# One-tensor-input forms of VectorE's key-half maximum, rounded reciprocal and one-column statistics in a four-layer attention kernel

## What was changed

The maximum over key halves becomes a reduction over the last axis of `mx_half`, a single tensor, where it was an elementwise maximum of two views of it. Six one-column steps that multiplied a tensor by a scalar column and added a second tensor become a multiply and an add with two scalar columns. The rounded part of the reciprocals is computed by a second reciprocal from `zt` where it was copied from the first reciprocal's result, so that the semaphore wait between them is gone. Steps, order and all other instructions are the same.

```diff
--- before.py
+++ after.py
@@ -1764,9 +1764,8 @@
                 dve.bn_aggr(g_mv[:, :], g_bn[:, :, :].rearrange("p a s -> p (a s)"))\
                    .then_inc(sem.g_dve, 1)
                 dve.wait_ge(sem.g_dve, b.at(PER.g_dve, 2))
-                dve.scalar_tensor_tensor(out=g_mv[:, 1:2], in0=g_mv[:, 0:1],
-                                         scalar=g_mv[:, 0:1], in1=g_mv[:, 1:2],
-                                         op0=ALU.mult, op1=ALU.add).then_inc(sem.g_stat, 1)
+                dve.tensor_scalar(g_mv[:, 1:2], g_mv[:, 0:1], g_mv[:, 0:1], g_mv[:, 1:2],
+                                  ALU.mult, ALU.add).then_inc(sem.g_stat, 1)
 
             def g_var(b):
                 dve.wait_ge(sem.g_sum, b.at(PER.g_sum, 1))
@@ -1774,9 +1773,8 @@
                 dve.tensor_scalar(g_gs[:, :], P_CHAIN[:, 0:2], -1.0, None, ALU.mult)\
                    .then_inc(sem.chain, 1)
                 dve.wait_ge(sem.chain, chain_left("g_var", b))
-                dve.scalar_tensor_tensor(out=g_ve[:, 0:1], in0=g_gs[:, 0:1],
-                                         scalar=g_gs[:, 0:1], in1=g_gs[:, 1:2],
-                                         op0=ALU.mult, op1=ALU.add).then_inc(sem.g_dve, 1)
+                dve.tensor_scalar(g_ve[:, 0:1], g_gs[:, 0:1], g_gs[:, 0:1], g_gs[:, 1:2],
+                                  ALU.mult, ALU.add).then_inc(sem.g_dve, 1)
                 dve.wait_ge(sem.g_dve, b.at(PER.g_dve, 3))
                 dve.tensor_scalar(g_ve[:, 1:2], g_ve[:, 0:1], -1.0, EPS, ALU.mult, ALU.add)\
                    .then_inc(sem.g_veps, 1)
@@ -1786,9 +1784,8 @@
                 dve.tensor_scalar(g_ac[:, 0:1], g_rs[:, :], col("gamma0"), None, ALU.mult)\
                    .then_inc(s_scale[0], 1)
                 dve.wait_ge(s_scale[0], b.at(1, 1))
-                dve.scalar_tensor_tensor(out=g_ac[:, 1:2], in0=g_gs[:, 0:1],
-                                         scalar=g_ac[:, 0:1], in1=col("beta0"),
-                                         op0=ALU.mult, op1=ALU.add).then_inc(sem.g_ac, 1)
+                dve.tensor_scalar(g_ac[:, 1:2], g_gs[:, 0:1], g_ac[:, 0:1], col("beta0"),
+                                  ALU.mult, ALU.add).then_inc(sem.g_ac, 1)
 
             def p_stat(b):
                 x = x1[b.parity]
@@ -1799,18 +1796,16 @@
                 dve.bn_aggr(p_mv[:, :], p_bn[:, :, :].rearrange("p a s -> p (a s)"))\
                    .then_inc(sem.p_dve, 1)
                 dve.wait_ge(sem.p_dve, b.at(PER.p_dve, 2))
-                dve.scalar_tensor_tensor(out=p_mv[:, 1:2], in0=p_mv[:, 0:1],
-                                         scalar=p_mv[:, 0:1], in1=p_mv[:, 1:2],
-                                         op0=ALU.mult, op1=ALU.add).then_inc(sem.p_stat, 1)
+                dve.tensor_scalar(p_mv[:, 1:2], p_mv[:, 0:1], p_mv[:, 0:1], p_mv[:, 1:2],
+                                  ALU.mult, ALU.add).then_inc(sem.p_stat, 1)
 
             def p_var(b):
                 dve.wait_ge(sem.p_sum, b.at(PER.p_sum, 1))
                 dve.tensor_scalar(p_gs[:, :], P_CHAIN[:, 0:2], -1.0, None, ALU.mult)\
                    .then_inc(sem.chain, 1)
                 dve.wait_ge(sem.chain, chain_left("p_var", b))
-                dve.scalar_tensor_tensor(out=p_ve[:, 0:1], in0=p_gs[:, 0:1],
-                                         scalar=p_gs[:, 0:1], in1=p_gs[:, 1:2],
-                                         op0=ALU.mult, op1=ALU.add).then_inc(sem.p_dve, 1)
+                dve.tensor_scalar(p_ve[:, 0:1], p_gs[:, 0:1], p_gs[:, 0:1], p_gs[:, 1:2],
+                                  ALU.mult, ALU.add).then_inc(sem.p_dve, 1)
                 dve.wait_ge(sem.p_dve, b.at(PER.p_dve, 3))
                 dve.tensor_scalar(p_ve[:, 1:2], p_ve[:, 0:1], -1.0, EPS, ALU.mult, ALU.add)\
                    .then_inc(sem.p_veps, 1)
@@ -1820,9 +1815,8 @@
                 dve.tensor_scalar(p_ac[:, 0:1], p_rs[:, :], col("gamma1"), None, ALU.mult)\
                    .then_inc(s_scale[1], 1)
                 dve.wait_ge(s_scale[1], b.at(1, 1))
-                dve.scalar_tensor_tensor(out=p_ac[:, 1:2], in0=p_gs[:, 0:1],
-                                         scalar=p_ac[:, 0:1], in1=col("beta1"),
-                                         op0=ALU.mult, op1=ALU.add).then_inc(sem.p_ac, 1)
+                dve.tensor_scalar(p_ac[:, 1:2], p_gs[:, 0:1], p_ac[:, 0:1], col("beta1"),
+                                  ALU.mult, ALU.add).then_inc(sem.p_ac, 1)
 
             def i_stat(b):
                 dve.wait_ge(sem.chain, chain_left("o_residual", b, 1))
@@ -1864,9 +1858,8 @@
                     after(dve, (sem.m_t, b.shift(-1), PER.m_t, r + 3))
                 g, h = r // 2, r % 2
                 two = mx_half[:, 2 * g:2 * g + 2, :, T // 2 * h:T // 2 * (h + 1), :]
-                dve.tensor_tensor(mx1[:, h, 32 * h:32 * h + 2 * T].rearrange("p (a e t) -> p a e t", e=2, a=2),
-                                  two[:, :, :, :, 0], two[:, :, :, :, 1], ALU.max)\
-                   .then_inc(sem.m_both, 1)
+                dve.reduce_max(mx1[:, h, 32 * h:32 * h + 2 * T].rearrange("p (a t) -> p a t", a=4),
+                               two.rearrange("p a e t k -> p (a e) t k"), AX.X).then_inc(sem.m_both, 1)
 
             def m_neg(b, r):
                 dve.wait_ge(sem.m_t, b.at(PER.m_t, r + 1))
@@ -1937,9 +1930,9 @@
             def o_recip(b, g):
                 dve.wait_ge(sem.o_z, b.at(PER.o_z, (g + 1) * 16))
                 dve.reciprocal(rz[:, g, :], zt[:, g, :]).then_inc(sem.o_dve, 1)
-                dve.wait_ge(sem.o_dve, b.at(PER.o_dve, 2 * g + 1))
                 after(dve, (sem.o_row, b.shift(-1), PER.o_row, (g + 1) * 32))
-                dve.tensor_copy(rz2[:, g, 0, :], rz[:, g, :]).then_inc(sem.o_dve, 1)
+                with nc.allow_low_precision(reason="rounded part of a split"):
+                    dve.reciprocal(rz2[:, g, 0, :], zt[:, g, :]).then_inc(sem.o_dve, 1)
                 dve.wait_ge(sem.o_dve, b.at(PER.o_dve, 2 * g + 2))
                 dve.tensor_tensor(rz2[:, g, 1, :], rz[:, g, :], f32(rz2[:, g, 0, :]),
                                   ALU.subtract).then_inc(sem.o_r, 1)
```

## The computation

```python
def layer0(x):                                    # layer 2 is alike, with an instance norm
    xn = group_norm(x, 8) * gamma + beta          # mean and variance of each group
    q, k, v = h @ Wq.T + bq, h @ Wk.T + bk, h @ Wv.T + bv      # h: xn as tokens
    attn = softmax(q @ k.T * C ** -0.5)
    return (attn @ v) @ Wp.T + bp + xn
def layer1(x):
    t = group_norm(x, 32) * gn_w + gn_b
    q, k, v = split_heads(t @ wq.T + bq, t @ wk.T + bk, t @ wv.T + bv)   # 8 heads of 16
    o = softmax(q @ k.T) @ v                      # per head, 1024 x 1024
    return o @ wp.T + bp + x
def layer3(x):
    Qn, Kn = l2_norm(Q), l2_norm(K)
    return gamma * (V.sum(-1) + Qn @ (Kn @ V.T)) / (N + Qn @ (Kn.sum(-1) + 1e-6))
```

## The kernel as it stood

| | before |
|---|---|
| median time | 6065.79 us (6059.42 to 6068.79) |
| the profiled execution's own time | 6072.29 us |
| its span | 6070.5 us |
| TensorE matmul busy | 5654.3 us (93%) |
| VectorE busy | 4776.8 us (79%) |
| ScalarE busy | 4113.2 us (68%) |
| GpSimd busy | 3465.6 us (57%) |
| mean granted TensorE clock | 0.981 |

### Profiler output for the unedited kernel

How to read it: one execution, slowest core, us unless ns; L and a number is a source line. 1 busy time by engine, 2 the same in 40 slices (tenths; PEclk the granted TensorE clock), 3 DMA queues, 4 the chain that set the end, 5 groups by cost and what they waited for, 6 DMA issues and landing times. The chain is left out here.

```text
span 6070.5 us, 83467 instructions
## 1 busy us (share of the span) xinstructions
PE 5654.3 (93%) x29330; PEld 2722.6 (45%) x29330; DVE 4776.8 (79%) x5813; ACT 4113.2 (68%) x5700; POOL 3465.6 (57%) x2742
## 2 busy tenths in 40 slices
PE   5899999999999999999999999999999999999986
PEld 3344444444444444444444444444444444444433
DVE  3778878888878888878888888888888888888862
ACT  3566677676677676677676677776677776677663
POOL 4355566555666555666555666555665555666533
PEclk7999999999999999999999999999999999999997
DMA  1011111111111111111111111111111111111100
GB/s 39 19 30 28 38 29 25 35 36 28 38 29 25 36 36 28 38 29 25 35 36 28 38 29 25 36 36 28 38 29 25 35 36 28 38 29 25 34 22 12
DMA packets 150720, 186.92 MB, mean 31 GB/s; under 512 B 45472, under 2 KB 113312, under 8 KB 150304
## 3 DMA queue, kind: packets, MB, share of 16 engines
q1 hardware_dynamic: 150304, 181.60, 13.4%
HBM read 17.93 MB, written 16.78 MB: 6 GB/s over the span
## 5 line engine op out<-in xcount | busy, mean ns | idle before, releaser
L1854 DVE TENSOR_REDUCE mx_half<-p_max 128x2 f32<-128x1024 f32 x2048 | 2500.2, 1221 | 569.7 <-PE p_max L2054 560.8
L1717 ACT ACTIVATE p<-p_head 128x1024 f32<-128x1024 f32 x2048 | 2092.7, 1022 | 1059.5 <-PE p_head L2054 835.1
L1581 POOL TENSOR_TENSOR fsum<-fsum,fp 128x512 f32<-128x512 f32 x768 | 999.3, 1301 | 922.9 <-ACT fp L1694 922.6
L1560 POOL TENSOR_TENSOR fp_lo<-fp,fp_hi 128x512 fp32r<-128x512 f32 x1024 | 1319.7, 1290 | 336.1 <-ACT fp L1694 336.1
L2054 PE MATMUL p_max<-ks,qs 63*128 63x512 f32 x4096 | 1013.4, 491 | 163.0 <-DVE mx_half L1854 97.1
L2054 PE MATMUL p_acc<-p,v 128*17 128x512 f32 x8192 | 1075.5, 602 | 0.7 <-ACT p L1717 0.6
L1692 ACT ACTIVATE fp_hi<-fp 128x512 fp32r<-128x512 f32 x1024 | 644.8, 630 | 475.2 <-DVE fp L1908 272.7
L2054 PE MATMUL p_head<-qs,ks 64*128 64x512 f32 x4096 | 914.2, 442 | 27.2 <-ACT p L1717 9.5
L2054 PEld LDWEIGHTS p_max<-ks,qs 63*128 63x128 f32 x4096 | 386.0, 185 | 1146.3 <-DVE mx_half L1854 829.1
L1694 ACT ACTIVATE fp<-fp 128x512 f32<-128x512 f32 x1024 | 632.0, 617 | 0.0
L2054 PEld LDWEIGHTS p_head<-qs,ks 64*128 64x128 f32 x4096 | 388.3, 186 | 497.2 <-ACT p L1717 346.0
(11 more groups left out here) (185 smaller groups left out, 8381.4 us busy)
## 6 DMA issues: line engine op xcount, KB each, us to landing
fsum<-f_rz SPq DMA_DIRECT2D x512, 64.0 KB, 2.2
qs<-cq_hi SPq DMA_DIRECT2D x128, 256.0 KB, 4.7
ks<-ck_hi SPq DMA_DIRECT2D x128, 256.0 KB, 4.5
x_in<-x_dram SPq DMA_DIRECT2D x32, 512.0 KB, 3.4
qs<-cq_lo SPq DMA_DIRECT2D x64, 256.0 KB, 4.5
ks<-ck_lo SPq DMA_DIRECT2D x64, 256.0 KB, 5.2
out_dram<-x SPq DMA_DIRECT2D x32, 512.0 KB, 2.7
o<-o SPq DMA_DIRECT2D x256, 32.0 KB, 2.0
```

The lines of the kernel that those rows point to most:

```text
L1560: pool.tensor_tensor(fp_lo[u % 2][:, :], fp[u % 2][:, :], f32(fp_hi[u % 2][:, :]), ALU.subtract).then_inc(f.plo, 1)
L1581: pool.tensor_tensor(dst, dst, fp[u % 2][:, :], ALU.add).then_inc(f.sum, 1)
L1717: act.activation(p1[slot][:, 2 * pr:2 * pr + 2, :], P_HEAD[:, :].rearrange("p (e n) -> p e n", e=2), ACT.Exp, scale=float(DH) ** -0.5).the ...
L1854: dve.reduce_max(mx_half[:, pr, :, t, kh], P_MAX[:, :].rearrange("p (e n) -> p e n", e=2), AX.X)\
```

## A guess before measuring

The prediction saw a fixed-order pipeline bound by TensorE and VectorE handing one maximum tile to and fro; of 114 us less VectorE time a third, some 38 us, would reach the end: 6028 us, between 5985 and 6070.

## Timing with the edit

The edit saved 1.3% of the run time.

| | before | after |
|---|---|---|
| median time | 6066.44 us (4 runs, 6059.42 to 6068.79) | 5987.47 us (4 runs, 5985.14 to 5992.32) |
| ratio, 95% interval | | 0.9866 [0.9854, 0.9879] |
| the profiled execution's own time | 6072.29 us | 5992.32 us |
| VectorE busy | 4776.8 us | 4661.9 us |
| mean granted TensorE clock | 0.981 | 0.985 |

The account below looks back on a forecast made before the run.

Parts of the forecast that it names:

- the sum: VectorE time expected to go: key-half maximum 63 us, p_mv 29, g_ve 14, second reciprocal for cast 8; together 114 us.
- the share that reaches the end: Part of VectorE's saved 114 us expected to shorten the kernel, put from two waits at a third, some 38 us.
- The other side: VectorE's one-input forms still wait for GpSimd, reciprocal lengthens VectorE, other waits absorb gains: costs 15 us, 6081 us; slower 0.09.

## Afterwards

### Why the direction was right and the size was half of the truth

**Right: long instructions were waits for GpSimd.** The prediction said that the rewritten steps lose waiting, not work. They did: the maximum over key halves went from 87.3 us (682 ns on average, up to 1303) to 23.7 us (175 to 191 ns), the one-column step on p_mv from 35.7 to 8.7 us, that on g_ve from 21.4 to 8.7 us. In the trace before, p_mv started at 3122.78 us, just behind a GpSimd operation that ran from 3122.71 to 3123.99 us, and ended at 3124.01 us; after, it takes 0.27 us while the same operation runs. The Trainium skill, "SBUF — State Buffer", section "Who interferes with whom", says that a VectorE instruction with two SBUF inputs contends with a GpSimd instruction that reads SBUF, and that a tensor reduction on this chip never contends; its section "Summary: rules for kernel authors" adds that the second one to issue fully blocks until the first finishes. The traces agree, with 1.23 us against 0.27 us for p_mv, and 191 ns as the longest of 128 reductions.

**Right in total, not in its terms: VectorE's time.** 114 us of busy time were forecast to go and 114.9 us went (4776.8 to 4661.9 us). The agreement is luck: the subtraction behind the rounded reciprocal, not rewritten, fell from 43.2 to 28.3 us and was not in the sum; the second reciprocal took 294 ns, not the 353 ns that were put down for it; and the four one-column steps that had been short grew from 7.0 to about 8.7 us each. Taken together the rows of the rewritten steps and of that subtraction lost 123 us, 8 us more than the engine's busy time did: another row, f_num's, grew by 3.5 us, and the rest was not traced.

**Wrong: the share that reaches the end.** The prediction began from a rule that held, that a microsecond of VectorE counts where TensorE was waiting for it, and then did not apply it place by place. The step that failed is the share "a third", read from two totals of waits (VectorE 560.8 us for TensorE's key scores, TensorE 104.4 us for VectorE's reads) and applied to all of the 114 us: 38 us. The whole change gave 79 us, 0.69 of it. No single share holds, as each part alone showed:

| part put in alone | VectorE's own rows, us less | time, us less |
|---|---|---|
| maximum over key halves | 63.6 | 8 |
| rounded reciprocals | 26.7 | 37 |
| one-column steps | 32.7 | 39 |

The main cause of the 79 us is therefore that the reciprocals and the one-column steps became shorter just ahead of hand-overs for which TensorE stood idle: 76 us together, with half of the VectorE time saved; the key halves, the largest term of the sum at 63 us, gave 8 us. The three alone add up to 84 us, near enough to 79 us that no interplay of the parts is seen.

**Why the key halves gave little.** Start times of the same VectorE step were compared in 20 images of the steady part, with the whole change alone and with 1.06 us of delay put back ahead of each long maximum. The maximum is 1.0 us late, the next read of the maximum tile 0.4 us, the one after 0.1 us, and some 6 us on the lag is 0.06 us: it has gone into short waits of VectorE for TensorE's next tile. The kernel before has the same slack, in a timeline at such a maximum:

```profile
3161.53 1.28 POOL L1560 TENSOR_TENSOR fp_lo<-fp,fp_hi 128x512 fp32r<-128x512 f32 x1
3161.56 1.29 DVE L1867 TENSOR_TENSOR mx<-mx_half 128x16 f32<-128x16 f32 x1
...
3162.77 1.22 DVE L1854 TENSOR_REDUCE mx_half<-p_max 128x2 f32<-128x1024 f32 x1
...
3163.64 0.39 PE L2054 MATMUL p_full<-fp_hi,f2v_lo 128*128 128x512 f32 x1
...
3164.04 0.50 PE L2054 MATMUL p_max<-ks,qs 63*128 63x512 f32 x2
```

The maximum waits 1.1 us for GpSimd, and the read behind it ends at 3163.99 us. TensorE has been busy with scores and values until 3164.03 us and writes the next maximum tile at 3164.04 us, with no idle time in its row: VectorE was late, and no matmul stood idle for it. With 67.9 us of plain work put back at these maxima the kernel took 5996.62 us, 9 us more than without; with the reduction for the key halves put in alone, a lead of 0.12 us per image was left over the kernel before, 4 us over 32 images.

**Why the other two gave more than a whole.** Behind p_mv TensorE stood idle for 1.01 us. In the kernel with the one-column steps alone the read after p_mv starts 0.93 us earlier than before (mean of 20 images). Some 8 us behind p_mv the images part in two groups. In 13 of the 20 the lead over the kernel before is 0.85 us and stays; g_ve adds 0.12 us for good, 0.97 us per image in all. In the other 7 it has grown to 2.98 us. In these 7 images of the kernel before, TensorE's granted clock fell to the lower of its two levels just behind p_mv. Around one of them, where p_mv starts at 2939.4 us, and at the same place after the whole change (stretch in us, its length, busy us of TensorE, its weight loads, VectorE, ScalarE and GpSimd, granted clock, DMA share, GB/s):

```profile
2939.00:2942.00 3.00, 1.76 (x6) 0.70 (x6) 2.93 (x5) 2.70 (x5) 1.50 (x2) 0.98 0.19 76
2942.00:2949.00 7.00, 7.00 (x26) 2.23 (x30) 4.58 (x11) 2.48 (x4) 1.62 (x2) 0.52 0.00 0
2949.00:2956.00 7.00, 6.45 (x40) 4.08 (x39) 4.47 (x5) 5.38 (x9) 3.87 (x3) 1.00 0.01 2
```

```profile
2910.35:2913.35 3.00, 2.73 (x14) 0.80 (x14) 2.90 (x7) 2.70 (x5) 1.50 (x2) 1.00 0.21 85
2913.35:2920.35 7.00, 6.41 (x37) 3.23 (x33) 5.34 (x11) 5.11 (x8) 2.93 (x3) 1.00 0.01 2
```

Before, TensorE is busy for 1.76 of the 3 us around p_mv, and for the next 7 us the clock stands at 0.52, nearly all of it the lower level (1.2 of 2.4 GHz); after, TensorE is busy for 2.73 us and the clock stays at 1.00. In the profiled executions the clock fell behind p_mv, in images 4 to 31, in 9 of 28 images of the kernel before, in 5 with the reciprocals alone and in 3 with the key halves alone; with the one-column steps alone, with the whole change and with the delay at the key halves it fell in none, and in no kernel did it fall anywhere else in these images. In these 7 images a fall cost 2.1 us (2.98 against 0.85 us of lead). So the delay at p_mv costs twice: as idle time of TensorE in every image, and as a slower TensorE in some. The prediction's sum had no term for the clock. Of the 39 us, 32 x 0.97 = 31 us at most are the first; the 8 us left are, as an estimate, the second.

That it is the place and not the wait for GpSimd: 30.8 us of plain VectorE work put back ahead of p_mv cost 42 us, 0.88 us in each image with a full clock, and with it the clock fell again, in 4 of the 28 images.

The reciprocals stand on VectorE just ahead of the step that reads TensorE's scores out of their buffer (fp<-p_sc), and TensorE's next scores wait for that read; in the kernel before:

```profile
3010.64 1.29 POOL L1552 TENSOR_TENSOR f0v_lo<-exact,f0v_hi 128x512 fp32r<-128x512 f32 x1 [0.35 <-ACT exact L1669]
...
3011.11 0.86 DVE L1942 CAST rz<-rz 128x32 fp32r<-128x32 f32 x1
...
3011.89 1.30 POOL L1581 TENSOR_TENSOR fsum<-fsum,fp 128x512 f32<-128x512 f32 x1
...
3012.01 1.23 DVE L1944 TENSOR_TENSOR rz<-rz 128x32 fp32r<-128x32 f32 x1
...
3013.15 0.68 DVE L1908 TENSOR_TENSOR fp<-p_sc,cw 128x512 f32<-128x512 f32 x1
...
3013.89 0.50 PE L2054 MATMUL p_sc<-f2q_hi,f2k_hi 128*128 128x512 f32 x1 [0.96 <-DVE fp L1908]
```

The cast ends with one GpSimd operation, the two-input subtraction of the parts then falls behind the next and ends with that one, at 3013.24 us, and TensorE is idle for 0.96 us. After the change the three steps are over sooner, and the subtraction ends with the first of the two GpSimd operations:

```profile
2978.74 1.29 POOL L1552 TENSOR_TENSOR f0v_lo<-exact,f0v_hi 128x512 fp32r<-128x512 f32 x1 [0.35 <-ACT exact L1669]
2978.83 0.35 DVE L1932 RECIPROCAL rz<-zt 128x32 f32<-128x32 f32 x1
2979.10 0.29 DVE L1935 RECIPROCAL rz<-zt 128x32 fp32r<-128x32 f32 x1
2979.43 0.65 DVE L1937 TENSOR_TENSOR rz<-rz 128x32 fp32r<-128x32 f32 x1
...
2980.87 0.40 PE L2047 MATMUL p_sc<-f2q_hi,f2k_hi 128*128 128x512 f32 x1
```

Over the run TensorE's idle time before these scores fell from 30.4 to 3.5 us. The lead per image is 1.25 us in the kernel with the reciprocals alone (0.12 us from the wait that is gone, 0.55 us from the cast, 0.58 us from the subtraction), and 37.5 us / 32 = 1.17 us per image were measured. VectorE's rows show less, 26.7 us or 0.83 us per image: the wait that is gone is no busy time, and the second pair of each image, whose cast had stood clear of GpSimd, got 0.11 us longer, which the 0.12 us of its own wait made good.

**The other side did not come.** The fear was that one-input forms wait for GpSimd too, as the cast with its single input did (0.86 us above, 183 ns at the median). None of the new forms did: 293 to 296 ns for the second reciprocals, 272 to 275 ns for p_mv. The Trainium skill, "SBUF — State Buffer", section "Who interferes with whom", lists copies, casts and tensor-scalar operations among those that can contend, in a mode that uses both ports and when their operands meet its conditions; the cast agrees with it, and the one-column operations of this kernel did not show it in any of 32 images.

**Open.** What decides in which images the clock falls behind p_mv is not shown: in the next image, with p_mv at 3122.78 us, TensorE was busy for 1.77 of the 3 us around it, and the clock stayed at 1.00. The number of falls differs between executions too. Their mean granted clock was 0.980 to 0.984 in every kernel in which p_mv was held up or padded, and 0.985 to 0.987 in the others, with one execution at 0.983; the 8 us that the estimate above puts down to the clock are therefore no fixed price.

### What to carry to other kernels

An instruction of a few elements whose longest case equals another engine's instruction, and ends with it, is probably waiting, and a one-input form can take it out of the other engine's way. What that is worth is read at each place: follow the next hand-over behind the long case and see whether the receiving engine's row has an idle time released by it; totals of waits over the span give no share that holds for every place. Look at TensorE's granted clock behind the idle time as well. A tiny step in front of such a hand-over (32 instructions, 27 us) can be worth more than one of more than twice the size that stands in slack (128 instructions, 64 us).

### What was not expected of the hardware

An idle time of TensorE of 1.0 us per image, behind p_mv, was followed by a fall of its granted clock to the lower level in 9 of 28 images; with that idle time gone the clock stayed at 1.00 in all 28.

One wait for GpSimd led to the next: the cast that ended with one GpSimd operation sent the two-input subtraction, 0.04 us later, behind the following one, and it took 1.23 us where it takes 193 ns at the median. A one-column multiply and add with two scalar columns takes 273 ns, where the form with a second tensor takes 220 ns when nothing holds it; the four steps that had never waited became 1.7 us slower each over the run.
